# Scale and shift of a normalisation folded into the next product's weights

**Trace summary.** The page is one execution under the profiler, slowest core; times in us unless marked ns, Lnnn a source line. Parts: engine busy times, 40 slices in busy tenths (PEclk is TensorE's granted clock), DMA queues, the critical chain, the costliest instruction groups (busy, mean ns, idle before and its releaser), DMA issues. The chain is left out here.

```text
span 4084.9 us, 36479 instructions
## 1 busy us (share of the span) xinstructions
PE 3392.4 (83%) x10444; PEld 1698.0 (42%) x10445; DVE 2431.3 (60%) x3024; ACT 1473.6 (36%) x2742; POOL 616.1 (15%) x753
## 2 busy tenths in 40 slices
PE   4778787878787876679969999999999999977991
PEld 1233333333333332246634444444444444436771
DVE  4599999999999999722214253434343434443335
ACT  1535354545444443123314232323323232323440
POOL 0000101010101010223300010110101010106771
PEclk9899898988998898789979999999999999988996
DMA  2122222222222222332220000010101010125447
GB/s 77 48 72 82 73 81 74 81 76 86 70 85 69 85 65 76 108 141 66 66 94 17 24 28 25 26 40 11 48 8 46 5 46 5 46 125 168 152 148 274
DMA packets 160949, 297.59 MB, mean 73 GB/s; under 512 B 27618, under 2 KB 84578, under 8 KB 159586
## 3 DMA queue, kind: packets, MB, share of 16 engines
q1 hardware_dynamic: 136914, 236.09, 18.1%
q0 software_dynamic: 20352, 57.17, 3.8%
q10 hardware_dynamic: 3600, 3.35, 0.2%
HBM read 202.37 MB, written 94.16 MB: 73 GB/s over the span
## 5 line engine op out<-in xcount | busy, mean ns | idle before, releaser
L1135 PE MATMUL ps<-hs,ident 128*128 128x512 f32 x1024 | 563.6, 702 | 231.2 <-DVE hs L1243 231.1
L1237 DVE TENSOR_TENSOR_SCAN hs<-dA,hs 128x2048 f32<-128x2048 f32 x128 | 565.5, 4418 | 7.4 <-DVE hs L1229 0.9
L394 POOL COPY rows<-new_slot 128x64 f32<-128x64 f32 x48 | 34.1, 739 | 2974.5 <-DVE new_pl L520 2962.1
L1135 PEld LDWEIGHTS ps<-hs,ident 128*128 128x128 f32 x1024 | 224.0, 225 | 558.0 <-issue 280.6
L1821 PE MATMUL ps<-pT,V 128*128 128x512 f32 x1024 | 449.3, 593 | 7.0 <-DVE pT L1929 7.0
L1193 ACT ACTIVATE dA<-dl,w_An 128x511 f32<-128x511 f32 x512 | 326.1, 709 | 339.9 <-DVE hs L1237 338.2
L1229 DVE TENSOR_TENSOR hs<-u,bb 128x2048 f32<-128x2048 f32 x128 | 292.5, 2285 | 12.5 <-PE ps L1135 11.5
L1243 DVE TENSOR_TENSOR hs<-hs,cb 128x2048 f32<-128x2048 f32 x128 | 290.1, 2267 | 0.0
L1821 PEld LDWEIGHTS ps<-pT,V 128*128 128x128 f32 x1024 | 190.2, 190 | 226.8 <-issue 218.1
L1366 POOL DMA_INDIRECT slots<-og,idt x232 | 241.8, 1042 | 273.7 <-DVE og L1454 197.6
L1872 ACT ACTIVATE pp<-ps,nm 128x512 f32<-128x512 f32 x256 | 172.3, 685 | 221.7 <-DVE nm L1913 211.9
(11 more groups left out here) (288 smaller groups left out, 5076.6 us busy)
## 6 DMA issues: line engine op xcount, KB each, us to landing
bb<-bcd SPq DMA_DIRECT2D x128, 256.0 KB, 3.4
cb<-bcd SPq DMA_DIRECT2D x128, 256.0 KB
xg<-sorted SPq DMA_DIRECT2D x232, 136.0 KB, 2.1
slots<-zeros SPq DMA_DIRECT2D x136, 128.0 KB, 1.8
mb<-modd SPq DMA_DIRECT2D x64, 256.0 KB, 4.1
qrg<-slots SPq DMA_DIRECT2D x16, 1024.0 KB, 8.0
rg<-slots SPq DMA_DIRECT2D x36, 256.0 KB, 3.5
w_Lr<-in_Lora SPq DMA_DIRECT2D x9, 576.0 KB, 3.7
```

The lines of the kernel that those rows point to most:

```text
L1135: ins = pe.matmul(ps[:, j, :], ident[:, :], m.hs[:, N % 3, j, :], start=False, stop=(N % NS == NS - 1))
L1237: dve.tensor_tensor_scan(state, m.dA[:, N % 2].rearrange("p j t -> p (j t)"), state, 0.0, ALU.mult, ALU.add).then_inc(s_h, 1)
```

**Timings so far.**

| | us |
|---|---|
| median of 3 executions (4080.09 to 4091.97) | 4081.73 |
| the profiled execution: its own time | 4086.61 |
| the profiled execution: its span | 4084.9 |
| VectorE busy between 530 and 730 us, of 200 | 193.11 |
| TensorE busy in the same stretch | 160.35 |
| ScalarE busy in the same stretch | 91.58 |
| setup block, VectorE from its first to its last instruction | 21.44 to 32.2 |
| VectorE's wait for the conditioner's deviation, in 8 sequences | 7.7, all of it in sequence 0 |

**Reference program.**

```python
# conditioner, per token (256 features)
out = jnp.einsum('btc,ec->bte', soma * gate, Wout)
mu = out.mean(-1, keepdims=True)
var = out.var(-1, keepdims=True)
y = (out - mu) / jnp.sqrt(var + 1e-05) * gamma + beta
# mixer
xz = jnp.einsum('bld,ed->ble', y, W_in)
xc, z = jnp.split(xz, 2, axis=-1)          # 512 + 512 features
# xc -> causal convolution of 4 taps -> silu -> scan with 16 states -> y
# y * silu(z) -> output product
```

**Modification.** gamma and beta leave the path of the sequences. In the setup, TensorE multiplies the mixer's input weights by beta (16 products with two equal columns, of which one is used), ScalarE copies the result to `bin_`, and then scales the weights' rows by gamma. The convolution's input and the gate add `bin_` as the bias of activations that were there before. The reciprocal square root is made by ScalarE as exp(-0.5 ln(var + eps)), in place of a square root there and a reciprocal on VectorE. VectorE is left with one product over both feature halves.

```diff
+            shift, scaled = sem("setup_input_shift"), sem("setup_input_scaled")
+            gamma, beta = vec[:, 3 * DC:4 * DC], vec[:, 4 * DC:5 * DC]
             with nc.Block() as block:
+                @block.tensor
+                def _(pe):
+                    pe.wait_ge(ld, 16 * (len(loads) + 4))
+                    for j in range(2 * JI):
+                        product(pe, ps[:, 0, 2 * j:2 * j + 2],
+                                [(Win[:, i, j * P:(j + 1) * P], beta[:, i:i + 1].to_broadcast([P, 2])) for i in range(DC)], shift)
...
                     act.activation(An[:, :, :], An[:, :, :], ACT.Exp).then_inc(exps, 1)
+                    act.wait_ge(shift, 2 * JI)
+                    act.activation(bin_[:, :].unsqueeze(2),
+                                   ps[:, 0, 0:4 * JI].rearrange("p (j o) -> p j o", o=2)[:, :, 0:1], ACT.Copy).then_inc(scaled, 1)
+                    for i in range(DC):
+                        act.activation(Win[:, i, :], Win[:, i, :], ACT.Copy, scale=gamma[:, i:i + 1]).then_inc(scaled, 1)
                     act.wait_ge(exps, 4)
                     act.activation(blend[:, :, :], blend[:, :, :], ACT.Exp).then_inc(exps, 1)
...
                 act.wait_ge(c_var, k + 1)
-                act.activation(c.std, ps[:, 6, :], ACT.Sqrt, bias=epst[:, :]).then_inc(c_std, 1)
+                act.activation(c.lnv, ps[:, 6, :], ACT.Ln, bias=epst[:, :]).then_inc(c_lnv, 1)
+                act.wait_ge(c_lnv, k + 1)
+                act.activation(c.rstd, c.lnv, ACT.Exp, scale=-0.5).then_inc(c_std, 1)
...
                 dve.wait_ge(c_std, k + 1)
-                ch.link(dve.reciprocal(c.rstd, c.std))
-                for j in range(DC):
-                    ch.step(dve.scalar_tensor_tensor(out=y[:, j, :], in0=c.oc[:, j, :], scalar=gamma[:, j:j + 1],
-                                                     in1=c.rstd, op0=ALU.mult, op1=ALU.mult))
-                for j in range(DC):
-                    ch.all_but(0 if j else 1)
-                    dve.tensor_scalar(y[:, j, :], y[:, j, :], beta[:, j:j + 1], None, ALU.add).then_inc(c_y, 1)
+                dve.tensor_tensor(y[:, :, :], c.oc, c.rstd.unsqueeze(1).to_broadcast([P, DC, T]),
+                                  ALU.mult).then_inc(c_y, 1)
...
-                pe.wait_ge(c_y, DC * (k + 1))
+                pe.wait_ge(c_y, k + 1)
...
-                    act.activation(m.xs[:, j, :], ps[:, 4 + j, :], ACT.Copy).then_inc(m_tap, 1)
+                    act.activation(m.xs[:, j, :], ps[:, 4 + j, :], ACT.Identity, bias=bin_[:, j:j + 1]).then_inc(m_tap, 1)
...
-                                    act.activation(m.sz[:, j, :], ps[:, 4 + j, :], ACT.Silu).then_inc(m_sz, 1)
+                                    act.activation(m.sz[:, j, :], ps[:, 4 + j, :], ACT.Silu,
+                                                   bias=bin_[:, JI + j:JI + j + 1]).then_inc(m_sz, 1)
```

More of the change, by code:

```diff
@@ L197, in load_first @@
             Win = sb("Win", [P, DC, 2 * DI])
+            bin_ = sb("bin", [P, 2 * JI])
             Wxd = sb("Wxd", [P, JI, DTR])
@@ L275, in _ @@
                             ch.step(dve.tensor_scalar(mix[:, j, d, :], ident[:, :], blend[:, j, d:d + 1], None, ALU.mult))
-            return (Wg, Wn1, Wn2, Wsoma, Wtemp, WoutC, Win, Wxd, Wxbc, Wdt, Wo, Wg0, bg0, vec, cw, An, alpha, bn2,
+            return (Wg, Wn1, Wn2, Wsoma, Wtemp, WoutC, Win, bin_, Wxd, Wxbc, Wdt, Wo, Wg0, bg0, vec, cw, An, alpha, bn2,
                     mix, Dg, Dc, h1, dts)
@@ L330, in build @@
                                        "temporal_product", "out_product", "variance_product"))
-        c_hg, c_ms, c_sm, c_wg, c_ts, c_std = (
+        c_hg, c_ms, c_sm, c_wg, c_ts, c_lnv, c_std = (
             sem("cond_" + n, stage) for n in ("hidden_ready", "mod_ready", "soma_ready", "gate_ready", "temporal_gate_ready",
-                                       "deviation_ready"))
+                                       "log_variance_ready", "scale_ready"))
         c_mst, c_mb = sem("cond_mod_stored", stage), [sem(f"cond_mod_spread_{i}", stage) for i in range(4)]
@@ L724, in cond_tensors @@
             c.soma, c.tg, c.sg, c.sq = c.cx, c.wg, c.gated, c.tr[:, 0]
-            c.std, c.rstd = c.cx[:, 0, :], c.cx[:, 1, :]
+            c.lnv, c.rstd = c.cx[:, 0, :], c.cx[:, 1, :]
             c.ab, c.pre = c.mb, c.tr[:, :, :, :].rearrange("p a c t -> p (a c) t")
@@ L1960, in build @@
             xm = sb("xm", [P, DC, T], scope=st)
-            (Wg, Wn1, Wn2, Wsoma, Wtemp, WoutC, Win, Wxd, Wxbc, Wdt, Wo, Wg0, bg0, vec, cw, An, alpha, bn2,
+            (Wg, Wn1, Wn2, Wsoma, Wtemp, WoutC, Win, bin_, Wxd, Wxbc, Wdt, Wo, Wg0, bg0, vec, cw, An, alpha, bn2,
              mix, Dg, Dc, h1, dts) = load_first(st)
```

**Predicted.** VectorE was taken to bound the mixers' stage, busy 193 of 200 us. The terms 30 - 1.4 + 2.4 - 7 gave a gain of 24 us, so 4058 us, between 4046 and 4072 in 8 cases of 10.

**Outcome.** The kernel now needs 0.77% less time.

The changed kernel took 4056.09 us (median of 5, 4042.02 to 4059.22) against 4083.0 us of before (median of 5, 4080.09 to 4091.97). The ratio is 0.9923, with a 95% interval from 0.9912 to 0.9934: faster, by some 31 us in the means (4084.62 and 4053.67). The profiled execution of the changed kernel took 4052.32 us, its span is 4050.5 us, 34.4 us less than that of before.

A forecast was written before the change was run, and what follows sets the result against it.

The forecast's parts named there:

- 4.3 us for each of seven sequences: Step 8 of seven sequences beside a scan: one product replaces 5.5 us of VectorE's work, 4.3 us less each, 30 us.
- Hidden work on ScalarE: Step 8: an added exponential of some 0.7 us and earlier table load stay hidden; about 1.4 us waiting in first scan.
- Sequence 0, 2.4 us gained: Sequence 0's plain chain: 4.4 us less on VectorE, 2.0 more on ScalarE, a gain of 2.4 us.
- The setup, 7 us lost: Setup: shift products, weight copy and scaling move the blend's exponential to 33 to 38; growth 5 to 11 us, likely 7.
- The strongest way to the slower side: Mixers' stage: TensorE can't follow, the 30 us return as waits for state buffers, setup costs 11, giving 4092 us.
- The sum: Whole kernel: 30 - 1.4 + 2.4 - 7 = 24 us gained, 4058 us; faster by over 0.3%: 0.83.

**Why the prediction was right, and where its terms were off.**

**What set the time.** The change made the kernel faster because VectorE, which sets the pace of the mixers' stage (193 of 200 us busy), lost a reciprocal of 3.35 us and some 1 us of other work in step 8 of each sequence, where the normalised y is made. From the end of sequence 0's preparation to that of sequence 7 its busy time fell by 30.6 us and the time by 30.5. With the reciprocal alone gone the kernel took 4061.97 us against 4085.53. With gamma and beta alone folded it took 4085.78, no different. And with 4.3 us of work whose result nobody reads put back on VectorE behind y, so that TensorE still got y early, it took 4083.54: the gain is VectorE's time. With TensorE's earlier start alone the seven sequences took 5.5 us less, where the whole change gave 30.5, in one profiled execution of each.

**4.3 us for each of seven sequences.** Right in step 8: from scan to scan it takes 13.24 us in place of 17.62, 4.38 less. Over the seven sequences 30.5 us came back, where 30 less 1.4 of waiting were forecast. But the even rate was not there. The first two sequences gained 6.0 and 6.8 us, the others 3.1 to 4.0. VectorE's idle time, which the forecast took to stay nearly as it was, fell by 1.6 and 2.3 us in the first two and rose by 0.3 to 1.2 us in the others. That these add up to nothing, 47.6 us before and 47.8 after, is luck. Three of the rises, 0.8 to 1.2 us, go with TensorE's clock, as the lines below show; why the first two fell stays open, as TensorE's skip products took the same time there in both kernels. TensorE's skip products in step 0 (D times x, the first into the sequence's sum) and VectorE's wait in step 3, in one sequence of the kernel before:

```profile
553.49 3.70 PE L1141 MATMUL ps<-xs,w_Dg 128*128 128x512 f32 x8 [2.58 <-DVE go L1250]
...
581.75 1.23 DVE L817 TENSOR_TENSOR gated<-x,wg 128x1024 f32<-128x1024 f32 x1 [0.78 <-ACT wg L783]
```

and in the same sequence of the changed kernel:

```profile
541.84 5.11 PE L1153 MATMUL ps<-xs,w_Dg 128*128 128x512 f32 x8 [2.57 <-DVE go L1263]
...
571.51 1.23 DVE L834 TENSOR_TENSOR gated<-x,wg 128x1024 f32<-128x1024 f32 x1 [1.79 <-ACT wg L798]
```

The same eight instructions, released in the same way after 2.6 us of idling, take 1.4 us longer, and VectorE waits 1.0 us longer. The two go together in all six traces, in the preparation of every sequence from 2 to 7: behind 3.70 us the wait is 0.77 or 0.78 us, behind more than 5.1 us it is 1.79, once 1.44. The granted clock over the first is 1.00, so 2.4 GHz; over the second the stretch of time shows 0.72 (us, then busy time of TensorE, its weight loads, VectorE, ScalarE and GpSimd, the granted clock, and share and GB/s of the transfers):

```profile
541.84:546.95 5.11, 5.11 (x9) 2.36 (x10) 5.11 (x2) 2.75 (x5) 0.00 (x0) 0.72 0.22 76
```

This is a mean of the two levels, 1.2 and 2.4 GHz, over the stretch. The kernel before went between fast and slow skip products (3.70 us in four of seven sequences); the changed one has them slow in five.

**Hidden work on ScalarE.** The forecast was that the added exponential, and a table load ahead of it, end before VectorE comes for the scale. Right. The scale is ready 2.0 us ahead of VectorE in a later sequence, and in the first scan, which has no routing beside it, VectorE waited 1.02 us, where about 1.4 was forecast. The exponential took 0.63 us. The Trainium skill, in "ScalarE: Activation LUTs", section "Table sets: the hidden batching unit", lists a set that holds both ln and exp, so that a logarithm followed by an exponential needs one load. The trace does not agree: between the two stands a load of 1.28 us in each of the eight sequences. In the seven sequences beside a scan it costs nothing, as the decays behind it need that table and had loaded it before; in sequence 0 it is one load more, in the open chain.

**Sequence 0, 2.4 us gained.** This sequence runs beside no scan, so the forecast took 4.4 us of VectorE off its chain and put 2.0 us of ScalarE on. The chain from the variance to y was shorter by 2.4 us. But TensorE, which idled 3.98 us in front of the input product and not 6.41, then took 1.1 us longer for it (9.74 us in the trace against 8.61; granted clock 0.73 in that stretch against 0.82). With some small differences, 1.57 us were left.

**The setup, 7 us lost.** This is the term that was mis-sized: the setup grew by 2.8 us, 0.24 of them weights that landed later. For the 32 shift products (beta times the input weights) 7.4 us were forecast, and they took 6.98, which is luck: the forecast had two instructions of 0.116 us for each, and each showed as one of 0.218 us on the average. ScalarE's copy of their result and its scaling of the weights by gamma took 2.2 us, and 2.3 were forecast. These terms put the blend's exponential, for which VectorE waits, at 31.2, and it came at 30.88. The forecast wrote 33 to 38 in spite of that: 38 is near what its terms give with TensorE at the lower clock, which did not show (the granted clock was 1.00 over the products), but 33 is above their sum at the higher one, from which a growth of 3.4 us follows and not 5. With the exponential moved ahead of ScalarE's wait for the products the setup's last product ended at 31.63 us in place of 35.02, 0.8 of it by weights that landed earlier, so ScalarE's order had held it.

**The strongest way to the slower side**, in which TensorE can't follow and the gain comes back as waits for state buffers, did not happen: these waits were 11.5 us before and 9.4 us after.

**The sum.** 4058 us was forecast and 4056.09 measured. That it came so near is in part luck. A gain of 24 us was forecast; the profiled span fell by 34.4, the mean by 31 and the median by 26.9, as single executions of the changed kernel differ by 17 us. What makes that spread was not tested. The span's 10.4 us more are the smaller loss in the setup (4.2 us), 1.9 us more over the seven sequences, 2.9 at the end of the mixers' stage and 2.2 behind it, less 0.8 in sequence 0. Of the 2.9 us, 1.7 are a wait for the gating that went from 3.29 to 1.59 us, as the state products ahead of it took 3.70 us and not 5.40, and 1.0 is the wait for the last gating, from 7.69 to 6.72. The 2.2 us behind the stage are within its play: in all six traces that stretch took between 2369.4 and 2373.3 us.

**What to carry to other kernels.**

- In a stage where one engine is busy almost all the time and the others have slack, price a change by that engine's rows alone. The reciprocal of 128x512 values, 3.35 us on VectorE, was worth moving to ScalarE at 0.63 us and a table load that was due anyway; one experiment that puts the saved time back behind the released result tells engine time from latency.
- Affine constants of a normalisation fold into the next weights for 2.8 us of setup, but the 1 us per sequence that this takes off VectorE is of the size by which its waits change, and alone it moved nothing (4085.78 against 4085.53 us).
- A new wait in a setup block belongs behind whatever another engine is waiting for: here the exponential behind it made VectorE wait 2.60 us.

**What the runs showed of the hardware.**

- TensorE's eight skip product instructions, the same in the same kernel and behind the same idle time of 2.58 us, took either 3.70 us or 5.1 to 5.4 us. What stood just ahead of them does not tell which: in the changed kernel the two groups of state products before them took 6.68 and 5.40 us ahead of the 3.70, and 6.71 and 5.40 us ahead of the 5.11 one sequence later. Counted by the sequence whose sum they begin, in the kernel of before, from sequence 2 on, and in that with the reciprocal alone moved to ScalarE it alternates from one sequence to the next (in the latter, from sequence 1: 5.40, 3.70, 5.40, 3.70, 5.38, 3.70, 5.36 us); with gamma and beta alone folded it stays at 5.13 or 5.14 us from sequence 2 to sequence 7. The changed kernel with the blend's exponential moved forward, its setup shorter by 3.4 us, reached the last gating 1.3 us later than the changed kernel itself, in one execution of each. So a gain of 3.4 us ahead of the stage could not be read at its end. The Trainium skill, in "TensorE: Matmul & The Clock Gate", section "Part 1: The HAM clock gate", says that the same kernel can show another count of slow matmuls with the gate's phase at its start. The rows above fit that; no trace shows the phase itself.
- A product of two columns with 128x128 weights showed as one instruction of 0.218 us (32 in 6.98 us), one of eight columns as two of 0.116 us (16 in 1.85 us), with a granted clock of 1.00 in both places: in products this narrow, the columns cost next to nothing.
- A bias is not free on ScalarE: the activations of 128x512 out of PSUM that feed the gate took 0.60 us without it and 0.69 us with it, under the same function.
